# The values of an attention chunk moved between the two pairs of scores of the chunk two later

## The chip, the cores and the metric

The kernel runs on all 8 cores of one Trainium2 chip, each core on its own 512 of the 4 x 1024 tokens. The metric is the device time of the slowest core in microseconds, from a few executions of the same program. No core talks to another while it runs.

## The reference, cut to what matters

The reference is one transformer block on x of shape (4, 1024, 128): a layer norm, then the sum of x, attention and a mixture of experts. The change touches attention alone.

```python
xn = layernorm(x)
q = (xn @ Wq.T)                       # 8 heads of 32
kv = xn @ Wkv_down.T                  # rank 64
k, v = kv @ Wk_up.T, kv @ Wv_up.T
attn = softmax(q k^T * 32**-0.5)      # all 1024 keys of the batch
out = (attn @ v) @ Wo.T
x + out + ffn(xn)                     # ffn: 8 experts, top 2 of 9 gates, exact gelu
```

## The kernel before

TensorE (PE), VectorE (DVE), ScalarE (ACT), GpSimd (POOL) and SyncE (SP) each run an order that is written out by hand; they meet through counting semaphores. The first two thirds of the program (to about 77 us) do the norm, the experts, the projections to q, k and v, and the maxima of the scores. The rest is the attention loop.

**Tiles.** The 8 heads form G = 2 groups of 4. The 1024 keys form KC = 8 chunks of 128. One step i of the loop (0 to 15) is one chunk of one group: g = i // 8, c = i % 8. Its work is:

- *scores(i, pair)*, PE, line 804: two heads of the chunk, one matmul each of 128 keys by 512 queries, into two banks of PSUM. There are two pairs to a chunk. A pair is a *turn*; the turns go round a ring of three places (`RING = (0, 4, 6)`, two banks each).
- *the exponential*, ACT, line 454: one ACTIVATE for a pair, from the two banks into half of `P[i % 8]` in SBUF. It counts `drained` up by one. It needs the pair's scores (`st_ready`). From chunk 8 on the first one of a chunk also waits until the values and the sum of the chunk 8 earlier have read the buffer.
- *values(i)*, PE, line 841: four matmuls of 32 columns, one for each head and each in its own quarter of the array's columns, which accumulate attn @ v over the chunks of the group. The trace has two MATMUL records for each, so eight to a chunk. It needs both exponentials of chunk i.
- *add_up(i)*, DVE, line 635: adds the chunk's P to the running sum `sums`, from which the softmax denominator comes.
- *denominators*, PE, line 855: matmuls with a matrix of ones over `sums` and over the last chunk's P. Those of group 0 stand after the loop's step 11 (`DEN_AFTER`); the logarithm and exponential that invert them (ACT, lines 433 and 439) stand between the exponentials of chunks 11 and 12. They take one turn of the ring, so the turns after step 11 are counted one higher.

**What a pair of scores waits for.** Turn t waits for `drained >= t - 2`, that is for the exponential of turn t - 3, the last reader of its place in the ring:

```python
turn = turn_of(i, pair)          # 2 * i + pair, one more after step 11
if turn >= 3:
    pe.wait_ge(drained, turn - 2)
```

values(i) waits for `drained >= turn_of(i, 1) + 1`, the exponential of the chunk's second pair; values(0) also for the gating of expert 6 (`yg_done`), and values(8) for a transpose of the maxima.

**The tail.** After the loop PE does values(14), the ones-matmuls over the last P (they wait for the last exponential), those over `sums` for the first half of the queries, values(15), those over `sums` for the second half, and then the output projection (line 864). Each half's inversion on ACT and normalisation on DVE lie between.

Of the kernel before, what the change touches and what calls it, by code (L numbers as in the profile page):

```python
# [85 lines left out]
def turn_of(i, pair):  # L86

    return 2 * i + pair + (i > DEN_AFTER)
# [10 lines left out]
def build(nc, x_d, xT_d, w_d, kvw_d, const_d, out_d):  # L99
    gates_d = nc.dram_tensor("gates_d", (E1 * OT, 128), fp32, kind="Internal").ap()  # L100
    ctx = ExitStack()
    with ctx:
# [232 lines left out]
        def _(act):  # L335
# [45 lines left out]
            def unit(kind, g=0, *_):  # L381

                if kind == "q":
                    act.wait_ge(q_ready, 1)
                    nc.scalar.copy(q_hi[:, :, :], psum[:, AUX:AUX + 2, :]).then_inc(unit_hi_set, 1)
                elif kind == "k":
                    act.wait_ge(k_ready, g + 1)
                    nc.scalar.copy(k_hi[:, :, W * g:W * g + W],
                                   psum[:, K_BANKS[g]:K_BANKS[g] + 2, :]).then_inc(unit_hi_set, 1)
                elif kind == "v":  # L390
                    act.wait_ge(v_ready, 1)
                    nc.scalar.copy(v[:, 0:4, :].rearrange("p (b t) d -> p b (t d)", b=2),
                                   psum[:, AUX:AUX + 2, :]).then_inc(v_read, 1)
# [262 lines left out]
        def _(pe):  # L656
# [74 lines left out]
            def wait_read(u):  # L731
                pe.wait_ge(aux_read, count(u))
# [57 lines left out]
            def scores(i, pair):  # L790
                g, c = divmod(i, KC)
                turn = turn_of(i, pair)
                if c == 0 and pair == 0:
                    pe.wait_ge(stacked[g], 16 * 6 * HG)
                    pe.wait_ge(ones_in, 16)
                    pe.wait_ge(max_in[g], 16)
                if turn >= 3:
                    pe.wait_ge(drained, turn - 2)
                elif turn == 0:
                    pe.wait_ge(gelu_done, S)  # L800
                elif turn == 1:
                    wait_read(LAST_MAX[1])
                for j in range(2):
                    last = nc.tensor.matmul(psum[:, RING[turn % 3] + j, :], kst[:, g, 2 * pair + j, 128 * c:128 * c + 128],  # L804
                                            qst[:, g, 2 * pair + j, :], start=True, stop=True)
                last.then_inc(st_ready, 1)
# [25 lines left out]
            def values(i):  # L832
                g, c = divmod(i, KC)
                pe.wait_ge(drained, turn_of(i, 1) + 1)
                if i == 0:
                    pe.wait_ge(yg_done, E - 1)
                if i == KC:
                    pe.wait_ge(maxT_set, 2)
                for h in range(HG):
                    rows = slice(HD * h, HD * h + HD)  # L840
                    last = nc.tensor.matmul(psum[rows, PS_O[g], :], v[:, c, 128 * g + HD * h:128 * g + HD * h + HD],  # L841
                                            P[i % PB][:, h, :], start=c == 0, stop=c == KC - 1, skip_group_check=True)
                last.then_inc(pv_done, 1)


            def denominators(g, c, bank, cols, first, last):
                if c is None:
                    pe.wait_ge(dve_sums, sums_upto(KC * g + SUMMED[g], cols.start // (W // 2)))
                    src = sums[:, g]
                else:  # L850
                    pe.wait_ge(drained, turn_of(KC * g + c, 1) + 1)
                    src = P[(KC * g + c) % PB]
                for h in range(HG):
                    rows = slice(HD * h, HD * h + HD)
                    end = nc.tensor.matmul(psum[rows, bank, cols], ones[:, 0:HD], src[:, h, cols], start=first, stop=last,  # L855
                                           skip_group_check=True)
                if last:
                    end.then_inc(den_done, 1)
# [9 lines left out]
            for i in range(1, G * KC):  # L868
                for pair in range(2):
                    if (i, pair) not in begun:  # L870
                        scores(i, pair)
                if i == TURN_1_AT:
                    unit("turn", 1)
                if i >= 2:
                    values(i - 2)
                if i == DEN_AFTER:

                    pe.wait_ge(drained, turn_of(DEN_AFTER, 1) - 1)
                    whole = slice(0, W)
                    alone = range(SUMMED[0] + 1, KC)  # L880
                    denominators(0, None, PS_D[0], whole, True, not alone)
                    for c in alone:
                        denominators(0, c, PS_D[0], whole, False, c == KC - 1)
# [47 lines left out]
```

## Time and profile before

| | |
|---|---|
| runs, us | 120.11, 120.05, 119.31 (median 120.05) |
| the profiled execution | 119.38 us |
| span of its slowest core (core 1) | 117.5 us |
| spans of the cores | 116.4 to 117.5 us |
| granted TensorE clock | 0.997 to 1.000 |
| busy share: PE, DVE, ACT, POOL | 95%, 76%, 69%, 48% |

The span runs from the first to the last instruction of a core; about 1.9 us of the execution lie outside it. Times in the rows below are microseconds from the start of the span of core 1. PE is the matmuls, PEld the loading of their stationary operand, which runs beside them. Matmuls are pipelined: a record lasts longer than the distance to the next one's start, so the cost of work in a row is read from start to start.

### The profile page before, as it was taken

The numbers are of one execution on the slowest core, as the hardware profiler recorded it, in microseconds if no ns is written. First come the engines' busy times: TensorE is split into PE (matmuls) and PEld (weight loads), VectorE is DVE, ScalarE is ACT, GpSimd is POOL, SyncE is SP. The second block draws the span as 40 slices with busy tenths as digits, with TensorE's granted clock in tenths as the row PEclk, the third lists the DMA queues.
The fourth block names the chain that finished last, engine by engine and source line by source line (L and its number), as shares of the span: only waits on it lengthen the run. The fifth ranks groups of instructions, "written<-read, shape, count | busy, mean of one in ns | idle before, by whom it ended". The sixth has DMA issues, their size and how long they took to land.

```text
span 117.5 us, 1610 instructions; the slowest of 8 cores (116.4 to 117.5 us)
## 1 busy us (share of the span) xinstructions
PE 112.2 (95%) x555; PEld 61.0 (52%) x555; DVE 88.8 (76%) x100; ACT 81.4 (69%) x128; POOL 56.0 (48%) x52
## 2 busy tenths in 40 slices
PE   6998999999999999999999999989999999999990
PEld 6863334554675757666566565653343433243350
DVE  0646886247977987888878788837999999989941
ACT  4337997593764847648466576379989989899440
POOL 2000042429599899999999999992000000000000
PEclk9999999999999999999999999999999999999999
DMA  3796045059999899963798000000000000000002
GB/s 78 119 218 257 0 138 150 35 166 276 323 416 283 244 250 227 269 173 89 168 218 200 29 0 3 0 0 11 0 0 0 0 0 0 6 0 0 0 0 89
DMA packets 5832, 13.03 MB, mean 111 GB/s; under 512 B 1340, under 2 KB 2304, under 8 KB 5824
## 3 DMA queue, kind: packets, MB, share of 16 engines
q1 hardware_dynamic: 5536, 12.66, 39.2%
q10 hardware_dynamic: 288, 0.26, 0.6%
q8 instruction: 4, 0.07, 0.3%
q14 instruction: 4, 0.03, 0.1%
HBM read 7.87 MB, written 0.28 MB: 69 GB/s over the span
## 4 chain that ended last, share of the span: by engine, by line
PE 84%; DMA 5%; DVE 5%; ACT 3%; SPq 1%; issue 1%
PE psum L804 15%; PE psum L841 13%; PE psum L215 11%; PE psum L217 9%; PE psum L216 9%; PE psum L726 8%; PE psum L782 6%; DMA x<-x_dram 5%; PE psum L700 3%; PE psum L855 2%; DVE halfmax L566 2%; PE psum L864 2%; PE psum L767 2%; PE psum L756 2%; PE psum L745 1%; DVE k_lo L493 1%
## 5 line engine op out<-in xcount | busy, mean ns | idle before, releaser
L566 DVE TENSOR_REDUCE halfmax<-psum 128x4 f32<-128x2048 f32 x16 | 36.7, 2293 | 9.8 <-PE psum L782 9.7
L454 ACT ACTIVATE P<-psum 128x1024 f32<-128x1024 f32 x32 | 30.7, 1029 | 4.0 <-PE psum L804 3.7
L294 POOL TENSOR_TENSOR w_lo<-w_f,w_hi 128x512 fp32r<-128x512 f32 (+1 forms) x14 | 16.7, 1208 | 23.1 <-ACT w_hi L355 19.8
L294 POOL TENSOR_TENSOR h_lo<-hf,h_hi 128x512 fp32r<-128x512 f32 x21 | 26.4, 1293 | 0.0
L635 DVE TENSOR_TENSOR sums<-sums,P 128x2048 f32<-128x2048 f32 (+1 forms) x12 | 25.3, 2114 | 1.3 <-ACT P L454 0.3
L403 ACT ACTIVATE hf<-psum 128x512 f32<-128x512 f32 x32 | 19.2, 601 | 6.1 <-PE psum L217 5.4
L402 ACT ACTIVATE h_hi<-psum 128x512 fp32r<-128x512 f32 x21 | 12.6, 602 | 11.9 <-PE psum L217 11.9
L804 PE MATMUL psum<-qst,kst 97*128 97x512 f32 x64 | 19.5, 424 | 0.2 <-ACT P L454 0.2
L804 PEld LDWEIGHTS psum<-qst,kst 97*128 97x128 f32 x64 | 10.8, 188 | 13.4 <-ACT P L454 9.8
L841 PE MATMUL psum<-P,v 128*32 128x512 f32 x128 | 16.8, 603 | 0.0
L215 PE MATMUL psum<-xhi,w_lo 128*128 128x512 f32 x28 | 14.4, 514 | 0.0
L726 PE MATMUL psum<-hf,w_f 128*128 128x512 f32 x22 | 11.5, 606 | 0.0
L217 PE MATMUL psum<-xlo,w_hi 128*128 128x512 f32 x28 | 11.1, 396 | 0.0
L216 PE MATMUL psum<-xhi,w_hi 128*128 128x512 f32 x28 | 11.0, 393 | 0.0
L310 POOL TENSOR_TENSOR acc<-acc,yg 128x512 f32<-128x512 f32 x8 | 10.4, 1296 | 0.4
L215 PE MATMUL psum<-h_hi,w_lo 128*128 128x512 f32 x21 | 9.1, 432 | 0.0
L216 PE MATMUL psum<-h_hi,w_hi 128*128 128x512 f32 x21 | 8.3, 393 | 0.0
L217 PE MATMUL psum<-h_lo,w_hi 128*128 128x512 f32 x21 | 8.2, 393 | 0.0
L782 PE MATMUL psum<-k_hi,q_hi 32*128 32x512 f32 x64 | 8.1, 495 | 0.1
L215 PEld LDWEIGHTS psum<-xhi,w_lo 128*128 128x128 f32 x28 | 5.3, 188 | 4.8 <-issue 3.5
L782 PEld LDWEIGHTS psum<-k_hi,q_hi 32*128 32x128 f32 x64 | 3.1, 181 | 6.9 <-DVE halfmax L566 4.0
L589 DVE TENSOR_TENSOR yg<-psum,gbc 128x512 f32<-128x512 f32 x8 | 5.5, 684 | 1.2 <-POOL acc L310 1.1
(95 smaller groups left out, 120.5 us busy)
## 6 DMA issues: line engine op xcount, KB each, us to landing
w_f<-w_dram SPq DMA_DIRECT2D x7, 512.0 KB, 7.1
kst<-k_hi SPq DMA_DIRECT2D x16, 128.0 KB, 2.7
gbc<-gates_d SPq DMA_DIRECT2D x2, 768.0 KB, 11.8
qst<-q_hi SPq DMA_DIRECT2D x16, 64.0 KB, 3.4
kst<-k_lo SPq DMA_DIRECT2D x8, 128.0 KB, 2.7
w_f<-w_dram SPq DMA_DIRECT2D x2, 256.0 KB, 6.3
gbc<-gates_d SPq DMA_DIRECT2D x1, 512.0 KB, 9.6
qst<-q_lo SPq DMA_DIRECT2D x8, 64.0 KB, 3.2
```

The lines of the kernel that those rows point to most:

```text
L215: nc.tensor.matmul(out, w_lo, m_hi, start=start, stop=False)
L216: nc.tensor.matmul(out, w_hi, m_hi, start=False, stop=False)
L217: return nc.tensor.matmul(out, w_hi, m_lo, start=False, stop=stop)
L294: return nc.gpsimd.tensor_tensor(out, whole, high.bitcast(fp32), ALU.subtract)
L403: nc.scalar.activation(hf[:, e % 2, c, :], src, ACT.Gelu).then_inc(gelu_done, 1)
L454: nc.scalar.activation(P[i % PB][:, 2 * pair:2 * pair + 2, :], psum[:, bank:bank + 2, :], ACT.Exp, scale=SCALE).then_inc(drained, 1)
L566: nc.vector.reduce_max(halfmax[:, g, kh, :, qt], psum[:, AUX:AUX + HG, :], AX.X).then_inc(aux_read, 1)
L635: nc.vector.tensor_tensor(sums[:, g, :, cols], before[:, :, cols], P[i % PB][:, :, cols], ALU.add).then_inc(dve_sums, 1)
L726: last = nc.tensor.matmul(out, w_f[:, e, F + 128 * c:F + 128 * c + 128], hf[:, e % 2, c, :], start=c == 0, stop=c == FC - 1)
L782: last = nc.tensor.matmul(psum[:, AUX + h, :], q_hi[rows, g, 128 * qt:128 * qt + 128], k_hi[rows, g, W * kh:W * kh + W], start=True, stop= ...
L804: last = nc.tensor.matmul(psum[:, RING[turn % 3] + j, :], kst[:, g, 2 * pair + j, 128 * c:128 * c + 128], qst[:, g, 2 * pair + j, :], star ...
L841: last = nc.tensor.matmul(psum[rows, PS_O[g], :], v[:, c, 128 * g + HD * h:128 * g + HD * h + HD], P[i % PB][:, h, :], start=c == 0, stop= ...
```

## The change

In the loop, values(i - 2) stood behind both pairs of scores of chunk i. Now it stands between them. The waits inside the functions are the same, and so is every other engine's order.

```diff
                 for pair in range(2):
                     if (i, pair) not in begun:
                         scores(i, pair)
+                    if pair == 0 and i >= 2:
+                        values(i - 2)
                 if i == TURN_1_AT:
                     unit("turn", 1)
-                if i >= 2:
-                    values(i - 2)
                 if i == DEN_AFTER:
 
                     pe.wait_ge(drained, turn_of(DEN_AFTER, 1) - 1)
```

PE's order at the start of the loop, before (L804 are scores, L841 values, L788 the transpose of the maxima; the first pair shown is the second of chunk 1):

```order
L804 MATMUL psum<-qst,kst 128x512 [waits drained]
L804 MATMUL psum<-qst,kst 128x512
L788 MATMUL psum<-ident,qmax 16x128 [waits yg_done,qmax_set]
L804 MATMUL psum<-qst,kst 128x512 [waits drained]
L804 MATMUL psum<-qst,kst 128x512
L804 MATMUL psum<-qst,kst 128x512 [waits drained]
L804 MATMUL psum<-qst,kst 128x512
L841 MATMUL psum<-P,v 32x512 [waits yg_done,drained]
L841 MATMUL psum<-P,v 32x512 x3
```

and now:

```order
L804 MATMUL psum<-qst,kst 128x512 [waits drained]
L804 MATMUL psum<-qst,kst 128x512
L788 MATMUL psum<-ident,qmax 16x128 [waits yg_done,qmax_set]
L804 MATMUL psum<-qst,kst 128x512 [waits drained]
L804 MATMUL psum<-qst,kst 128x512
L841 MATMUL psum<-P,v 32x512 [waits yg_done,drained]
L841 MATMUL psum<-P,v 32x512 x3
L804 MATMUL psum<-qst,kst 128x512 [waits drained]
L804 MATMUL psum<-qst,kst 128x512
L804 MATMUL psum<-qst,kst 128x512 [waits drained]
L804 MATMUL psum<-qst,kst 128x512
L841 MATMUL psum<-P,v 32x512 [waits drained]
```

The first values follow one pair; after them the second pair of a chunk and the first pair of the next one stand together again.

PE's order at step 11 as of now (L855 are the denominators of group 0); before, both pairs of chunk 11 stood ahead of the values, the denominators right behind them, and then both pairs of chunk 12:

```order
L804 MATMUL psum<-qst,kst 128x512 [waits drained]
L804 MATMUL psum<-qst,kst 128x512
L841 MATMUL psum<-P,v 32x512 [waits drained]
L841 MATMUL psum<-P,v 32x512 x3
L804 MATMUL psum<-qst,kst 128x512 [waits drained]
L804 MATMUL psum<-qst,kst 128x512
L855 MATMUL psum<-sums,ones 32x512 [waits dve_sums,drained]
L855 MATMUL psum<-sums,ones 32x512 x3
L804 MATMUL psum<-qst,kst 128x512 [waits drained]
L804 MATMUL psum<-qst,kst 128x512
L841 MATMUL psum<-P,v 32x512 [waits drained]
L841 MATMUL psum<-P,v 32x512 x3
```

Here two pairs stand alone: the second of chunk 11, between values and denominators, and the first of chunk 12, between denominators and values.

PE's order at the end of the loop, from the first pair of chunk 15 on, now; before, the second pair stood ahead of both values:

```order
L804 MATMUL psum<-qst,kst 128x512 [waits drained]
L804 MATMUL psum<-qst,kst 128x512
L841 MATMUL psum<-P,v 32x512 [waits drained]
L841 MATMUL psum<-P,v 32x512 x3
L804 MATMUL psum<-qst,kst 128x512 [waits drained]
L804 MATMUL psum<-qst,kst 128x512
L841 MATMUL psum<-P,v 32x512 [waits drained]
L841 MATMUL psum<-P,v 32x512 x3
L855 MATMUL psum<-P,ones 32x256 [waits drained]
L855 MATMUL psum<-P,ones 32x256 x3
```

The last pair of scores now comes one set of values later, with values(14) alone between it and the first denominators.

## Rows read from the trace of the kernel before

**Rows 1.** Spans and granted clock of the cores: core 1 and the two dies.

```profile
core 1: 117.5 us, clock 1.000
...
die 0 (median of its cores): 116.9 us, clock 1.000
die 1 (median of its cores): 116.7 us, clock 1.000
```

**Rows 2.** The page's costliest groups; busy us, mean ns of one, idle before and releaser.

```profile
L454 ACT ACTIVATE P<-psum 128x1024 f32<-128x1024 f32 x32 | 30.7, 1029 | 4.0 <-PE psum L804 3.7
...
L635 DVE TENSOR_TENSOR sums<-sums,P 128x2048 f32<-128x2048 f32 (+1 forms) x12 | 25.3, 2114 | 1.3 <-ACT P L454 0.3
...
L804 PE MATMUL psum<-qst,kst 97*128 97x512 f32 x64 | 19.5, 424 | 0.2 <-ACT P L454 0.2
...
L841 PE MATMUL psum<-P,v 128*32 128x512 f32 x128 | 16.8, 603 | 0.0
```

**Rows 3.** Timeline, one chunk mid-loop: start, length, engine, line, xcount, [idle <-releaser].

```profile
87.86 1.94 ACT L454 ACTIVATE P<-psum 128x1024 f32<-128x1024 f32 x2 [0.18 <-PE psum L804]
...
88.17 1.07 PE L841 MATMUL psum<-P,v 128*32 128x512 f32 x8
89.16 0.76 PEld L804 LDWEIGHTS psum<-qst,kst 97*128 97x128 f32 x4 [0.84 <-ACT P L454]
89.16 1.20 PE L804 MATMUL psum<-qst,kst 97*128 97x512 f32 x4
```

**Rows 4.** The chain that ended last, same stretch: start, time on it, what.

```profile
88.24 0.99 PE psum L841 x8
89.23 1.12 PE psum L804 x4
```

**Rows 5.** Waits, 84 to 99 us: who for whom, us in total, times, longest.

```profile
PEld psum L804 <- ACT P L454: 5.0, 6, 0.8
...
ACT P L454 <- PE psum L804: 1.1, 6, 0.2
```

**Rows 6.** Timeline at the start of the loop, 76 to 81.9 us.

```profile
77.03 5.61 ACT L454 ACTIVATE P<-psum 128x1024 f32<-128x1024 f32 x6 [0.93 <-PE psum L804]
...
78.15 0.71 PE L804 MATMUL psum<-qst,kst 97*128 97x512 f32 x2
...
79.02 0.73 PE L804 MATMUL psum<-qst,kst 97*128 97x512 f32 x2 [0.17 <-ACT P L454]
...
79.69 1.07 PE L841 MATMUL psum<-P,v 128*32 128x512 f32 x8
...
80.68 1.20 PE L804 MATMUL psum<-qst,kst 97*128 97x512 f32 x4
```

**Rows 7.** Timeline at step 11, 98.7 to 102.8 us.

```profile
98.77 1.07 PE L841 MATMUL psum<-P,v 128*32 128x512 f32 x8
...
99.65 1.04 PE L855 MATMUL psum<-sums,ones 128*32 128x512 f32 x8
...
100.62 1.20 PE L804 MATMUL psum<-qst,kst 97*128 97x512 f32 x4
100.76 0.60 ACT L433 ACTIVATE log_den<-psum 128x512 f32<-128x512 f32 x1 [0.33 <-PE psum L855]
```

**Rows 8.** Timeline at the end of the loop, 106.9 to 113 us.

```profile
107.00 1.20 PE L804 MATMUL psum<-qst,kst 97*128 97x512 f32 x4
107.85 1.95 ACT L454 ACTIVATE P<-psum 128x1024 f32<-128x1024 f32 x2 [0.18 <-PE psum L804]
...
108.13 1.92 PE L841 MATMUL psum<-P,v 128*32 128x512 f32 x16
...
109.87 1.05 PE L855 MATMUL psum<-P,ones 128*32 128x256 f32 x16
...
112.02 0.61 PE L855 MATMUL psum<-sums,ones 128*32 128x256 f32 x8
```

**Rows 9.** Timeline of DVE, 103.6 to 111.9 us: the sums of chunks 12 to 14.

```profile
103.89 7.16 DVE L635 TENSOR_TENSOR sums<-sums,P 128x2048 f32<-128x2048 f32 x4 [0.30 <-ACT P L454]
```

## Prediction, made before the changed kernel ran

> **What bounds the kernel now.** I read the clocks first, then the page's groups, then the chain, and then the timeline at the places where the order changes. The clock is full on all cores and the two dies agree within 0.2 us, so the spans can be taken as they are [rows 1]. The change lies in the attention loop alone, so only the stretch from about 78 us to the end counts.
>
> Three engines run almost level there. A chunk costs ACT two exponentials of 1029 ns as recorded [rows 2]; two in a row take 1.94 us mid-loop [rows 3]. A full sum costs DVE some 2.3 us, and there are 12 for 16 chunks [rows 2]. PE starts one chunk's values at 88.17 and its next scores at 89.16 [rows 3]: 0.99 us for values. The scores then take 1.12 us on the chain, and the two pieces follow each other without a gap [rows 4]. So a chunk costs PE 0.99 + 1.12 or 1.13 = 2.12 us, against 1.94 for ACT, and ACT shows the difference as 0.18 idle before the first of its two exponentials, released by PE [rows 3, 5]. **PE sets the pace in mid-loop.**
>
> One view speaks against this. The waits put 5.0 us of the weight loads' idle time down to ACT, up to 0.84 us at a time [rows 3, 5]. But the load at 89.16 is that of the first pair, whose ring place was freed two chunks before. Even the second pair needs only the exponential that ended about 88.88 (87.86 plus one exponential of about 1.02). Nothing that had to end was still running. The 0.84 is PE streaming the values, and the name is that of an event long past. I come back to it as a rival.
>
> **What the order really does in mid-loop.** Before: [a b] V [a b] V, with a and b the two pairs of a chunk and V the values. Now: a V [b a'] V [b' a''] V. In the steady part a V still stands between blocks of four score matmuls; only the names in the block have changed. The ring is counted by turns and treats a and b alike, so each pair still has the place of the turn three earlier, over a microsecond free by the times above. The values need the second exponential of the chunk two earlier, which ended more than a pair's time before. No wait appears or goes there, and the chunk still costs 2.12 us. So there the change gains nothing and loses nothing. What is left is the two ends and step 11.
>
> **The prices.** A block of four score matmuls takes 80.68 to about 81.81, 1.13, as in mid-loop. A pair followed by values takes 79.02 to 79.69, that is 0.67 [rows 6]. The difference is 0.46 for two matmuls, 0.23 each, so a block carries 1.13 - 4 x 0.23 = 0.21 at its two edges whatever its size. A set of values ahead of scores takes 0.99 [rows 3]; with other 32-column matmuls behind it, it takes 98.77 to 99.65, 0.88 [rows 7], or half of 108.13 to 109.87, 0.87 [rows 8]. So a change from 32-column matmuls to scores costs another 0.12. One additional block of scores therefore costs about **0.33 us** with no more work in it.
>
> The Trainium skill's page "TensorEngine Tiling (Array Packing)", section "Tiling Modes", says that a change of the tiling mode, not merely of the tile, drains TensorE. That speaks against this change, since it adds such changes, and the trace agrees with an edge that costs 0.33 per block. Had the rows shown no such price, the sum below would be about 0.6 us lower.
>
> **Start of the loop: a gain of 0.41 us on PE.** From the first pair of chunk 2 at 78.15 to the next block at 80.68 are 2.53 us, 0.41 more than a chunk's 2.12; the second pair waited there for an exponential until 79.02 [rows 6]. Now V(0) stands in that gap. Its own wait is met: ACT runs from 77.03, and the second exponential of chunk 0 is the first of these, done before 78.15; the transpose just ahead already waited for a later count of the gating. V(0) starts at 78.15 + 0.67 = 78.82, the second pair at 79.81, after its exponential at about 79.0. The next values come at 79.81 + 1.13 = 80.94 and then every 2.12 us: V(9), eight chunks later, at 97.90, against 98.77 before. Those 0.87 us are the 0.41 and the pair of 0.46 that V has overtaken. ACT feels little: until about 85 us it works off a backlog without a gap, and the PE times above stay ahead of it.
>
> **Step 11: a loss of 0.33.** V(9) at 97.90, the lone second pair at 98.89, denominators at 99.56, the lone first pair of chunk 12 at 99.56 + 0.97 (99.65 to 100.62 [rows 7]) = 100.53, V(10) at 101.20, the next block at 102.19. ACT's logarithm started at 100.76 [rows 7]. Now the denominators are ready at about 100.6, but the exponential ahead of it is that of the lone pair: its scores begin at 98.89, the exponential follows a block's start by 0.84 or so (107.00 to 107.85 [rows 8]), at 99.73, and ends at 100.75. So the logarithm stays where it was, and I price it at zero. Its cover is these 0.02 us; if it goes, ACT is later by that and catches up in the 0.18 per chunk.
>
> **End of the loop: the last exponential comes later.** From the block at 102.19 two chunks lead to the last full block at 106.43 (second pair of 14, first of 15). V(13) starts at 107.56, the last pair at 107.56 + 0.99 = 108.55. Its exponential starts 0.85 later, at 109.40, and ends at 110.42 by the 1029 ns of one. The exponential before it is ready at about 107.7 and through by 109.3, so it does not hold it up. Before, the last exponential ended at 107.85 + 1.95 = 109.80, and the first denominator matmuls followed at 109.87, with PE just out of its values [rows 8]. Now PE ends V(14) at 108.55 + 0.67 + 0.87 = 110.09 and then waits 0.4 us, until 110.49. That is **0.62 us later than 109.87**. Everything behind (denominators, V(15), second half, inversion, projection) is a string of the same length and moves with it.
>
> DVE stays off the path: its first late sum starts at 103.89 [rows 9] on the exponential of the second pair of 12. That pair's block now begins at 102.19, its exponential at about 103.03 and ends 104.05, so the sums begin perhaps 0.16 later and end at 103.89 + 7.16 + 0.16 = 111.2. Their last reader comes at 112.02 + 0.62 [rows 8]. DMAs, POOL and the other queues are not moved past by anything.
>
> **The sum.** -0.41 (gap filled) + 0.33 (lone blocks at step 11) + 0.70 (the last pair behind V(13): it began at 107.00 + 0.57 before, would by the first two terms begin at 107.49, and begins 1.06 later; of that 0.36 is absorbed: the last exponential used to start 1.20 after its pair began, held up by the one ahead of it, and now starts 0.85 after) = +0.62 us. The span goes from 117.5 to 118.1, and the profiled execution from 119.38 to 120.0. The median shown, 120.05, is 0.67 above that execution. Against it I forecast 120.05 + 0.6 = **120.65 us**.
>
> **Bounds.** Never shown before is a pair of scores between two 32-column blocks in full flow. From below it costs 0.46, its bare matmuls: with three such pairs ahead of or at the last scores (chunk 2, 11 and 12), the last pair starts 0.6 earlier, and the sum is 0. From above it costs 0.87, the largest distance for a pair in the rows (78.15 to 79.02, which holds a wait [rows 6]): 4 x 0.2, the last pair included, more, +1.4. I take 0.67, the row nearest in kind. Hence 120.05 to 121.45 around the median; the runs shown reach 0.74 below it.
>
> **Rivals.** About what a measurement of this kernel can tell from no change is 1%, or 1.2 us.
>
> *The exponentials do bound PE (faster).* If the 0.84 before the first pair's load were a true wait, V would now fill a wait in each chunk, and the loop would run at ACT's 1.94. For it: the releaser named in the waits [rows 5]. Against it: the gapless chain [rows 4] and the ended exponential above. Its price: about eight idle pieces of 0.18 and 0.33 at the logarithm would go, 1.8 us, but DVE caps it. The sums can end earlier only by their 0.30 of idle, and their reader could come closer by 112.02 - 111.05 = 0.97: at most 1.27. That gives 118.8 us. It decides if PE truly idles over 0.1 us per chunk. Chance 0.10.
>
> *Edges cost nothing extra (no change).* If the drain is hidden, the gain at the start meets the late exponential: 0, 120.05 us. Against it: 0.99 for values before scores, 0.87 before others. Chance 0.17.
>
> *Lone pairs are dear (slower).* Place: the weight loads of the four lone pairs (chunks 2, 11, 12, 15) between two 32-column blocks. If each costs the 0.87 of the upper bound, the last exponential is late by 1.4 us, 121.45. It passes 1% from about 0.82 per pair. For it: no row shows such a pair running without a wait. Against it: the edges of larger blocks are short. Chance 0.12.
>
> The forecast itself has 0.61. That the change would not do what it says is out: the order on PE is moved as written.
>
> **Range and chances.** 119.5 to 121.3: the zero case with the runs' spread below, nearly the dear pairs above. Faster by over 1%: 0.06 (the rival at its full size only, since it just reaches the line). Slower by over 1%: 0.13, the dear pairs and the forecast's upper edge. Within 1%: 0.81.
>
> **What would show it.** Right: mid-loop still 2.12 us from V to V with ACT's 0.18 gaps, now before a chunk's second exponential; V(0) near 78.8, V(9) near 97.9; V(10) near 101.2; last exponential ending near 110.4 and a wait of 0.4 on PE before the denominators of the last P. Wrong: a pitch under 2.05, another releaser than PE for ACT, sums that end after their reader, or a tail whose length from the last exponential changed.

## The result, and the profile of the changed kernel

| | before | changed |
|---|---|---|
| median, us (21 runs each) | 119.85 | 120.36 |
| ratio to before | | 1.0042, 95% interval 1.0022 to 1.0061 |
| profiled execution, us | 119.38 | 119.97 |
| spans of the cores, us | 116.4 to 117.5 | 117.0 to 118.0 |
| from the transpose ahead of the loop to the last result in SBUF, us | 37.15 to 37.19 | 37.71 to 37.75 |

The change costs half a microsecond, 0.42%, inside the 1% that was to count as no change but clear of zero. The last row of the table is the better ruler here. It runs, on each core, from the start of the transpose of the maxima (PE, line 788) to the end of the last addition to the output (DVE, line 652). Everything the change moves lies inside, and the start of the program lies outside: on the eight cores of the kernel before the transpose starts anywhere from 77.04 to 78.12 us. Over the eight cores the stretch differs by 0.04 us within an execution. One profile is kept of each kernel, so how it repeats between executions is seen only indirectly: a run below that leaves PE's order as before gives 37.17. The medians over the cores say **+0.58 us** (37.16 to 37.74). I call it *the stretch* below. Ratios are taken over fast executions alone; a slow one now and then (133.90 us, one of the 21 before) is left out, and within one profile the stretch is the same to 0.06 us on cores with a lower granted clock and without.

The timeline of PE on the slowest core (4) of the changed kernel, at the start of the loop. Columns as in [rows 3]: start, length, engine, line, how many.

```profile
78.13 0.71 PE L804 MATMUL psum<-qst,kst 97*128 97x512 f32 x2
78.76 1.06 PE L841 MATMUL psum<-P,v 128*32 128x512 f32 x8
79.76 1.20 PE L804 MATMUL psum<-qst,kst 97*128 97x512 f32 x4
80.88 1.06 PE L841 MATMUL psum<-P,v 128*32 128x512 f32 x8
```

V(0) starts at 78.76, right behind the first pair, and the wait of the second pair for an exponential [rows 6] is gone. From the first pair to the second V are now 2.75 us, where the pair, V and a block of four need 0.63 + 1.00 + 1.12: no gap.

The same kernel and view at step 11, and the last blocks with the exponentials around them:

```profile
97.87 1.06 PE L841 MATMUL psum<-P,v 128*32 128x512 f32 x8
98.86 0.73 PE L804 MATMUL psum<-qst,kst 97*128 97x512 f32 x2
99.52 1.07 PE L855 MATMUL psum<-sums,ones 128*32 128x512 f32 x8
100.52 0.73 PE L804 MATMUL psum<-qst,kst 97*128 97x512 f32 x2
101.18 1.06 PE L841 MATMUL psum<-P,v 128*32 128x512 f32 x8
...
106.44 1.19 PE L804 MATMUL psum<-qst,kst 97*128 97x512 f32 x4
107.57 1.06 PE L841 MATMUL psum<-P,v 128*32 128x512 f32 x8
108.56 0.73 PE L804 MATMUL psum<-qst,kst 97*128 97x512 f32 x2
109.22 1.06 PE L841 MATMUL psum<-P,v 128*32 128x512 f32 x8
110.41 1.07 PE L855 MATMUL psum<-P,ones 128*32 128x256 f32 x16
```

```profile
107.20 1.94 ACT L454 ACTIVATE P<-psum 128x1024 f32<-128x1024 f32 x2 [0.18 <-PE psum L804]
109.33 1.02 ACT L454 ACTIVATE P<-psum 128x1024 f32<-128x1024 f32 x1 [0.19 <-PE psum L804]
```

From V(9) at 97.87 to V(10) at 101.18 are 3.31 us, against 98.77 to about 101.75 before: with two lone pairs this piece takes 0.33 more than with one block of four. At the end, V(14) is through at about 110.1, but the denominators start only at 110.41. The chain that ended last shows why: it leaves PE there for the first time since the loop began.

```profile
107.64 0.99 PE psum L841 x8
108.63 0.68 PE psum L804 x2
109.31 0.02 issue
109.33 1.03 ACT P L454
110.36 0.04 issue
110.41 1.50 PE psum L855 x24
```

The last pair, its exponential, the denominators: before, PE ran through this place without a gap [rows 8]. The sums on DVE start a little later than in [rows 9] and are not waited for:

```profile
104.01 7.15 DVE L635 TENSOR_TENSOR sums<-sums,P 128x2048 f32<-128x2048 f32 x4 [0.45 <-ACT P L454]
```

### The profile page after: what moved, and what is told of

The parts are those of the page before. It is cut to its first block, busy times and chain, and to the rows that moved or that the text cites. A ratio compares the mean times of both kernels' runs of the same rounds, so it can differ in the third digit from the quotient of the medians.

```text
span 118.0 us, 1610 instructions; the slowest of 8 cores (117.0 to 118.0 us)
## 1 busy us (share of the span) xinstructions
PE 113.1 (96%) x555; PEld 61.2 (52%) x555; DVE 88.8 (75%) x100; ACT 81.7 (69%) x128; POOL 56.1 (48%) x52
## 4 chain that ended last, share of the span: by engine, by line
PE 75%; DVE 5%; POOL 5%; DMA 5%; ACT 3%; issue 2%; SPq 1%; DVEq 0%
PE psum L804 14%; PE psum L841 13%; PE psum L215 9%; PE psum L217 8%; PE psum L216 7%; PE psum L726 6%; PE psum L782 5%; DMA x<-x_dram 5%; PE psum L700 3%; PE psum L855 2%; POOL h_lo L294 2%; DVE halfmax L566 2%; PE psum L864 2%; PE psum L767 2%; PE psum L756 2%
## 5 line engine op out<-in xcount | busy, mean ns | idle before, releaser
L804 PE MATMUL psum<-qst,kst 97*128 97x512 f32 x64 | 19.8, 426 | 0.0
L804 PEld LDWEIGHTS psum<-qst,kst 97*128 97x128 f32 x64 | 10.8, 188 | 14.4 <-ACT P L454 10.9
L841 PE MATMUL psum<-P,v 128*32 128x512 f32 x128 | 17.0, 604 | 0.0
L215 PE MATMUL psum<-xhi,w_lo 128*128 128x512 f32 x28 | 14.4, 514 | 0.0
L726 PE MATMUL psum<-hf,w_f 128*128 128x512 f32 x22 | 11.5, 606 | 0.0
L217 PE MATMUL psum<-xlo,w_hi 128*128 128x512 f32 x28 | 11.1, 396 | 0.0
L215 PE MATMUL psum<-h_hi,w_lo 128*128 128x512 f32 x21 | 9.1, 434 | 0.0
L217 PE MATMUL psum<-h_lo,w_hi 128*128 128x512 f32 x21 | 8.3, 394 | 0.0
L782 PE MATMUL psum<-k_hi,q_hi 32*128 32x512 f32 x64 | 8.1, 495 | 0.1
L215 PEld LDWEIGHTS psum<-xhi,w_lo 128*128 128x128 f32 x28 | 5.3, 188 | 4.8 <-issue 3.2
L782 PEld LDWEIGHTS psum<-k_hi,q_hi 32*128 32x128 f32 x64 | 3.1, 181 | 6.9 <-DVE halfmax L566 4.0
```

The lines of the kernel that those rows point to most:

```text
L215: nc.tensor.matmul(out, w_lo, m_hi, start=start, stop=False)
L217: return nc.tensor.matmul(out, w_hi, m_lo, start=False, stop=stop)
L726: last = nc.tensor.matmul(out, w_f[:, e, F + 128 * c:F + 128 * c + 128], hf[:, e % 2, c, :], start=c == 0, stop=c == FC - 1)
L782: last = nc.tensor.matmul(psum[:, AUX + h, :], q_hi[rows, g, 128 * qt:128 * qt + 128], k_hi[rows, g, W * kh:W * kh + W], start=True, stop= ...
```

## The experiments

All are edits of the kernel before or of the changed one. Ratios are to the kernel before on the same chip, whose median was 119.77 us beside the first four runs and 120.26 us beside the last four. The stretch is the median over the eight cores, which agree within 0.06 us, and is compared with the 37.16 above.

**The parts alone.** The loop is made to put the values between the pairs for some steps only. The first run does so for steps 2 to 10:

```diff
+                    if pair == 0 and 2 <= i < 11:
+                        values(i - 2)
                 if i == TURN_1_AT:
                     unit("turn", 1)
-                if i >= 2:
+                if i >= 11:
                     values(i - 2)
```

> Values between the pairs for steps 2 to 10 only; behind both pairs from step 11 on. Theory (PE's own string paces, a block of scores costs 0.33 us at its edges): V(0) fills the 0.41 us gap, no block is added, so PE runs 0.41 us ahead of before from V(0) to the end, and the last exponential with it: 0.4 to 0.5 us faster than before, ratio about 0.996. Rival (PE waits for exponentials in each chunk): the pitch of a chunk falls below 2.12 us for steps 2 to 10. Rival (edges are free and the change only shifts work): 0.4 faster too, told apart by the next runs.

Measured: 119.53 us, ratio 0.9976 (0.9955 to 0.9997). The stretch is 36.73, **-0.43**. Mid-loop, the timeline of PE on core 0:

```profile
83.54 1.06 PE L841 MATMUL psum<-P,v 128*32 128x512 f32 x8
...
85.66 1.06 PE L841 MATMUL psum<-P,v 128*32 128x512 f32 x8
```

The pitch from V to V is 2.12 us, as before. So the new order is worth nothing per chunk; its worth is the one gap at the start, and it reaches the end of the kernel whole.

The second run puts the values between the pairs in step 11 alone:

```diff
+                    if pair == 0 and i == 11:
+                        values(i - 2)
...
-                if i >= 2:
+                if i >= 2 and i != 11:
                     values(i - 2)
```

> Values between the pairs in step 11 only. One block of scores more (the two pairs of chunk 11 apart, the denominators behind the second). Edge theory: denominators end 0.33 us later, and all behind them: +0.33 us, ratio about 1.003. Free edges: 0. The 0.41 gap at the start stays as before.

Measured: 120.04 us, ratio 1.0020 (0.9998 to 1.0041), by the runs alone not told from zero. The stretch is 37.51, **+0.35**, on all cores within 0.03. On core 4:

```profile
97.94 0.73 PE L804 MATMUL psum<-qst,kst 97*128 97x512 f32 x2
98.60 1.06 PE L841 MATMUL psum<-P,v 128*32 128x512 f32 x8
99.59 0.73 PE L804 MATMUL psum<-qst,kst 97*128 97x512 f32 x2
```

One lone pair takes 0.66 to the start of the values; two of them 1.32, where a block of four takes 1.13. That is 0.19 of the 0.35. Most of the rest is the step's own set of values: it takes 0.99 ahead of scores (98.60 to 99.59), where it took 0.88 ahead of the denominators [rows 7].

The third does it in step 15 alone:

```diff
+                    if pair == 0 and i == 15:
+                        values(i - 2)
...
-                if i >= 2:
+                if 2 <= i < 15:
                     values(i - 2)
```

> Values between the pairs in step 15 only. The last pair of scores begins one set of values and one pair's edge later, at about 108.7 us against 107.57, its exponential ends at about 110.5 against 109.80, PE waits about 0.4 us for it, and the tail is of the same length: +0.7 us, ratio about 1.006. If the last exponential is not what the tail hangs on (the sums or PE's string instead), +0.1 to 0.33.

Measured: 120.55 us, ratio 1.0061 (1.0038 to 1.0084). The stretch is 37.83, **+0.67**. The last two pairs of scores (PE) and their exponentials (ACT), core 4:

```profile
107.10 0.73 PE L804 MATMUL psum<-qst,kst 97*128 97x512 f32 x2
...
108.75 0.73 PE L804 MATMUL psum<-qst,kst 97*128 97x512 f32 x2
```

```profile
107.95 1.03 ACT L454 ACTIVATE P<-psum 128x1024 f32<-128x1024 f32 x1 [0.19 <-PE psum L804]
109.53 1.02 ACT L454 ACTIVATE P<-psum 128x1024 f32<-128x1024 f32 x1 [0.55 <-PE psum L804]
```

ACT stands idle for 0.55 us ahead of the last exponential; the tail hangs on it. The three parts add up to -0.43 + 0.35 + 0.67 = +0.59, against +0.58 for the change as a whole.

**Is the loss at the end the last pair's place?** The changed kernel with V(13) back behind both pairs:

```diff
-                    if pair == 0 and i >= 2:
+                    if pair == 0 and 2 <= i < 15:
                         values(i - 2)
...
+                if i == 15:
+                    values(i - 2)
```

> The change with V(13) put back behind both pairs of chunk 15. If the loss at the end is only the last pair's place, the tail comes back whole and the kernel is 0.1 us faster than before (-0.41 + 0.33). If the phase shift itself delays it (chunk 14's second pair, and both of 15, begin together at about 106.4, and ACT needs 0.95 for each of the three), the last exponential ends at about 110.1 and the kernel stays 0.3 us slower than before, 0.2 faster than the change.

Measured: 120.25 us, ratio 1.0032 (1.0012 to 1.0051). The stretch is 37.44, **+0.28**: the second of the two expectations. So only half of the loss goes. The timeline of ACT and PE, core 2:

```profile
107.22 1.66 PE L804 MATMUL psum<-qst,kst 97*128 97x512 f32 x6
107.99 2.85 ACT L454 ACTIVATE P<-psum 128x1024 f32<-128x1024 f32 x3 [0.18 <-PE psum L804]
...
110.89 1.07 PE L855 MATMUL psum<-P,ones 128*32 128x256 f32 x16 [0.16 <-ACT P L454]
```

The last three pairs now come together, and ACT needs 2.85 us for them in a row. That an exponential ends too late is then no matter of the lone pair but of the shifted phase: at the end of the loop three exponentials are still to do where two were before.

**Is the 0.33 per block real, and does PE or ACT pace mid-loop?** Three runs. In the first the values of a chunk are done in two halves of the queries, one between the pairs, one behind both; in the second, the control, both halves stand behind both pairs. In both, each half opens its own accumulation in the same bank of PSUM, and the output of both is wrong, by the same relative error of 0.145; that a part of the first chunk's values is lost by the second opening is likely, not shown. The matmuls are the same in the two.

```diff
-            def values(i):
+            def values(i, cols=slice(0, W)):
...
-                    last = nc.tensor.matmul(psum[rows, PS_O[g], :], ..., P[i % PB][:, h, :],
+                    last = nc.tensor.matmul(psum[rows, PS_O[g], cols], ..., P[i % PB][:, h, cols],
...
-                last.then_inc(pv_done, 1)
+                if cols.stop == W:
+                    last.then_inc(pv_done, 1)
...
                     if pair == 0 and i >= 2:
-                        values(i - 2)
+                        values(i - 2, HALF[0])
...
+                if i >= 2:
+                    values(i - 2, HALF[1])
```

> The values of a chunk in two halves of the queries, one between the pairs and one behind both: the same matmul columns, one block of scores more per chunk, every pair alone. Edge theory: the pitch goes from 2.12 to about 2.45 us, and the kernel is 4.0 to 4.5 us slower than before. Free edges, or ACT as the pacer: the pitch stays 2.12 or falls, and the kernel is within 0.5 us of before. Dear lone pairs (0.87 each): pitch about 2.85, some 10 us slower.

> Control of the run before: the values in the same two halves, both behind both pairs. The cost of the halving itself: by the edge theory none, pitch 2.12 us and within 0.2 us of before. If halving costs something, it is to be taken off the run before.

Measured: the halves apart, ratio 1.0353 (1.0307 to 1.0398); the halves together, 1.0012 (0.9992 to 1.0032). The stretch is 41.54, **+4.38**, for the one and 37.23, +0.07, for the control. PE mid-loop in the first, core 0 (granted clock 1.000):

```profile
83.08 0.64 PE L841 MATMUL psum<-P,v 128*32 128x256 f32 x8
83.65 0.73 PE L804 MATMUL psum<-qst,kst 97*128 97x512 f32 x2
84.32 0.64 PE L841 MATMUL psum<-P,v 128*32 128x256 f32 x8
84.89 0.73 PE L804 MATMUL psum<-qst,kst 97*128 97x512 f32 x2
85.55 0.64 PE L841 MATMUL psum<-P,v 128*32 128x256 f32 x8
```

and in the control, core 0 (granted clock 1.000), with the four scores between the two rows:

```profile
86.04 1.07 PE L841 MATMUL psum<-P,v 128*32 128x256 f32 x16
...
88.17 1.07 PE L841 MATMUL psum<-P,v 128*32 128x256 f32 x16
```

The same sixteen records of values and four of scores take 2.47 us in four pieces (83.08 to 85.55) and 2.13 in two. The 0.34 is the price of one more block. Fourteen chunks at 0.34, less the gap of 0.43 that this order fills too, make 4.33; the stretch shows 4.38.

The two kinds of block differ in more than the tile: scores are fp32r, values are fp32 (the rows print both as f32). The trace of the kernel before has both changes apart, ahead of the loop. L726 is fp32 on the whole array, L782 fp32r in four tiles of 32 rows, and their neighbours are fp32r on the whole array. PE, core 1:

```profile
71.46 1.02 PE L726 MATMUL psum<-hf,w_f 128*128 128x512 f32 x2
72.21 0.51 PE L215 MATMUL psum<-h_hi,w_lo 128*128 128x512 f32 x1
72.55 0.39 PE L216 MATMUL psum<-h_hi,w_hi 128*128 128x512 f32 x1
72.78 0.40 PE L217 MATMUL psum<-h_lo,w_hi 128*128 128x512 f32 x1
73.11 0.51 PE L782 MATMUL psum<-k_hi,q_hi 32*128 32x512 f32 x4
73.55 0.50 PE L215 MATMUL psum<-h_hi,w_lo 128*128 128x512 f32 x1
73.89 0.40 PE L216 MATMUL psum<-h_hi,w_hi 128*128 128x512 f32 x1
```

An fp32r matmul takes 0.23 from start to start (72.55 to 72.78), an fp32 record 0.43 (a set of values is two, at 0.87). The two fp32 records and the L215 behind them take 1.09 (71.46 to 72.55), which is 2 x 0.43 + 0.23: the change of the type there and back costs nothing that shows. L217, the four tiles, which start together, and L215 take 1.11 (72.78 to 73.89), some 0.4 more than three times 0.23, with no change of the type. So the price goes with the tiles. These tiles are cut by rows and those of the values by columns, so this is the nearest case on record, not the same one; and no run takes the loading of the weights apart from the rest.

The third shortens the exponentials of the kernel before. From chunk 8 on it leaves out half of the queries, so the attention of these is wrong:

```diff
+                    cols = slice(0, W if i < PB else W // 2)
-                    nc.scalar.activation(P[i % PB][:, 2 * pair:2 * pair + 2, :], psum[:, bank:bank + 2, :], ACT.Exp,
+                    nc.scalar.activation(P[i % PB][:, 2 * pair:2 * pair + 2, cols], psum[:, bank:bank + 2, cols], ACT.Exp,
```

> The kernel before with exponentials over half of the queries from chunk 8 on (the other half of P is left as it was, so that half of the output is wrong): ACT needs about 0.6 us for a pair in place of 1.03. If PE's own string paces: pitch stays 2.12 us for chunks 9 to 15, with ACT's idle time grown to about 1 us per chunk; only the last exponential ends earlier, by 0.4 to 0.9, of which PE's values in the tail let through under 0.1. If the 0.84 us ahead of the weight load were a wait for an exponential: the pitch falls under 2.0.

Measured: 120.15 us, ratio 1.0005 (0.9985 to 1.0024). The stretch is 37.17, +0.01. ACT and then PE on core 6:

```profile
97.21 1.09 ACT L455 ACTIVATE P<-psum 128x512 f32<-128x512 f32 x2 [1.03 <-PE psum L805]
```

```profile
95.37 1.07 PE L842 MATMUL psum<-P,v 128*32 128x512 f32 x8
96.36 1.20 PE L805 MATMUL psum<-qst,kst 97*128 97x512 f32 x4
97.49 1.07 PE L842 MATMUL psum<-P,v 128*32 128x512 f32 x8
```

ACT works 1.09 us per chunk in place of 1.94 and waits 1.03 in place of 0.18, and the pitch stays 2.12. PE does not wait for exponentials mid-loop, whatever name stood beside its weight loads [rows 5].

**A better order from the same prices.** If a block costs 0.33 and ACT has 0.18 to spare per chunk, fewer and larger blocks must pay, as long as ACT is fed. I laid out PE, ACT and DVE with the measured durations and moved the sets of values until the end came earliest. The order is a table, from (step, pair) to the sets that follow it:

```diff
+VALUES_AFTER = {(2, 0): (0,), (3, 0): (1,), (4, 0): (2,), (5, 1): (3,), (6, 1): (4,), (7, 1): (5,),
+                (9, 0): (6,), (10, 0): (7,), (11, 1): (8,), (13, 0): (9, 10), (14, 0): (11,),
+                (15, 1): (12, 13, 14)}
...
-                    if pair == 0 and i >= 2:
-                        values(i - 2)
+                    for j in VALUES_AFTER.get((i, pair), ()):
+                        values(j)
...
-            values(G * KC - 2)
```

> Each set of values at the pair where its block fits ACT best: V(0) between the pairs of chunk 2, then a set behind every fourth or fifth pair, V(9) and V(10) together, V(12) to V(14) behind the last scores; 12 blocks of scores in place of 14. By the prices (0.33 per block, 0.23 per score matmul, 0.87 per set of values, 0.95 per exponential, 2.38 per sum) PE keeps ahead of ACT, ACT runs almost without a gap and the sums on DVE become the bound: 0.8 to 1.1 us faster than before, ratio about 0.992. If PE's waits for ring places come back instead, 0 to 0.4 faster.

Measured: **119.02 us, ratio 0.9911** (0.9885 to 0.9937). The stretch is 36.22, -0.94. ACT on core 6, and then the tail of PE and DVE:

```profile
85.23 6.70 ACT L455 ACTIVATE P<-psum 128x1024 f32<-128x1024 f32 x7 [0.18 <-PE psum L805]
92.14 7.47 ACT L455 ACTIVATE P<-psum 128x1024 f32<-128x1024 f32 x8 [0.20 <-PE psum L805]
```

```profile
109.18 1.05 PE L856 MATMUL psum<-P,ones 128*32 128x256 f32 x16
110.18 0.64 PE L856 MATMUL psum<-sums,ones 128*32 128x256 f32 x8
110.63 1.04 PE L842 MATMUL psum<-P,v 128*32 128x512 f32 x8
111.49 0.61 PE L856 MATMUL psum<-sums,ones 128*32 128x256 f32 x8
```

```profile
99.32 11.94 DVE L636 TENSOR_TENSOR sums<-sums,P 128x2048 f32<-128x2048 f32 x6
```

ACT's idle pieces of 0.18 come once in seven or eight exponentials, not once in two. The sums run without a wait and end at 111.26. From 109.18 to 110.18 is 1.00 for the first denominators, which took 0.86 before, so PE has begun to wait for the first half of the sums, and their second half is read 0.23 us after it is done. By the prices, two blocks fewer and the gap filled are 0.66 + 0.43 = 1.09, and the 0.14 of that wait brings it to 0.95, against 0.94 measured; this is an account by sums, no run takes the parts one by one. DVE is the next bound, as expected, though none makes DVE faster to show it. This order beats both kernels.

## Why the prediction was right, point by point

- *Mid-loop keeps its pitch.* Shown: 2.12 us in the changed kernel and in the first run, and unmoved when the exponentials were halved. The rival that exponentials bound PE is out. One reading on the way was too generous: the ring place of a block's second pair had been free for some 0.85 us when it began (88.88 to about 89.73), not over a microsecond; nothing hung on it.
- *Start, -0.41.* Measured -0.43. V(0) was forecast at 78.82 and came at 78.76.
- *Step 11, +0.33.* Measured +0.35 alone, and 0.33 in the changed kernel. V(10) was forecast at 101.20 and came at 101.18.
- *The price of a block, 0.33.* It was inferred from two distances between unlike neighbours, and the lone pair at 0.67 rested on one that followed a wait. Shown directly: 0.34 per chunk for the halves apart. The Trainium skill's page "TensorEngine Tiling (Array Packing)", "Tiling Modes", says that a change of the tiling mode drains TensorE; the trace agrees in that the price, 0.34 for one change more there and back, goes with the tiles and not with the element type in the nearest case on record. The rivals of free edges and of dear lone pairs (0.87) are out: a lone pair costs 0.66. The runs show the price, not what the array does in that time.
- *End, +0.70.* Measured +0.67 alone. The wait of PE came as forecast, but at about 0.3 us, not 0.4, since the last exponential ended at 110.35, not 110.42. The mis-sized term is the distance from a pair's start to its exponential. I took 0.85 from the first pair of a chunk; the second pair's is 0.77 or 0.78 (108.56 to 109.33 in the changed kernel). Both stand in the third run: 107.10 to 107.95 for the first, 108.75 to 109.53 for the second, each a lone pair. In the code the first exponential of a chunk has waits that the second has not. The distance grows with their number where ACT was free before it: 0.76 for a second pair that leads a block (changed kernel, chunks 4 to 10), 0.82 for a first pair with one wait more (kernel before, chunks 5 to 7), 0.84 with two (chunks 9 to 11). No run takes the waits away, so that they are the cause is argued.
- *What the prediction left out.* It told the end as one fact, the last pair behind V(13). The fourth run shows two: 0.30 us come from that place, and 0.28 would remain without it, of which the lone pairs of step 11 are not the cause (PE, 0.08 ahead by the first two terms, waits for ACT again). The sum was right because the string was followed by times, not because its cause was named fully.
- *The median.* Forecast 120.65, measured 120.36. Of the 0.29, some 0.2 is the base: three runs gave 120.05 for the kernel before, 21 give 119.85. The rest is the 0.04 of the stretch and what the median of runs leaves open.

## What to carry to other kernels

Swapping two steps of a loop usually only shifts the phase: count what stands in the cycle before and after, and if it is the same, look only at both ends and at what interrupts the loop. On PE, work in 32-column tiles and full-width work are dear to alternate (0.33 us there and back here), so group them as far as the buffers and the next engine allow. Read a wait's releaser together with that engine's own record: if the named event had ended earlier, it is not the cause, and a run with that engine made faster settles it.

## What the runs showed that was not expected

The exponential of a chunk's second pair follows its matmuls 0.06 to 0.08 us sooner than that of the first. And the ruler: with only a part of the program changed, the distance between two of its own instructions repeated within 0.06 us over the eight cores of every profile, and its three parts summed to the whole within 0.01 us, while medians of whole runs could not tell 0.35 us from zero.
